# Double state buffers, an early final norm and a new step order in a decoder layer with 32 experts

### What does this kernel compute?

```python
x = layernorm(x + attn(x))              # attn: S = a*S + (1-a)*x over time; y = S @ W.T + b + conv5(x)
x = layernorm(x + mlstm(x, ctx))        # 8 heads of 64, exponential gates, 512 queries and keys
x = layernorm(x + moe(x))               # 32 experts, top 2, capacity 160 rows, and 16 small shared experts
# router: input is x and, per row, mean, std (ddof=1), min, max, l2 norm, share of |x| < 1e-6
# layernorm(x) = (x - mean(x)) / sqrt(var(x) + 1e-5); x is (8, 512, 512), float32
```

### Which lines change?

`ST` and `cv` get two buffers, and the wait of the inputs for the retention goes back one batch more; ScalarE makes the inputs early in the step, and VectorE scans and adds taps in other places of the step, in step 0 early in it. TensorE's step calls values, scores and the maxima in another order. The third norm's mean comes from the sums that VectorE accumulates while it adds the residual, and its variance from ScalarE's squares about the mean; GpSimd makes the router's sum of squares from the same numbers, where ScalarE squared the normalised rows before. The final norm starts when 30 of the 32 experts have landed: all rows are loaded, normalised (statistics on VectorE, scaling on ScalarE) and stored while expert 31 runs, and the rows that belong to the last two experts are gathered again, normalised and stored over the first ones. The gate tensors also share rows of two buffers, and some signs change sides. `retained` is now `state_scan` followed by `taps`.

```diff
-        ST = room.take(C, T)
-        cv = room.take(C, T)
+        ST = [room.take(C, T) for _ in range(2)]
+        cv = [room.take(C, T) for _ in range(2)]
...
 
-            sp.wait_ge(st_y, 32 * NE)
...
                 sp.dma_start(fin[b], src).then_inc(ld_f[b], 16)
             for b in range(NB):
-                sp.wait_ge(*fi_v.at("out", Batch(0, b)))
+                sp.wait_ge(*fi_a.at("out", Batch(0, b)))
                 sp.dma_start(out_d[b].rearrange("(a p) d -> p a d", p=P), fin[b]).then_inc(st_f, 16)
             sp.wait_ge(st_f, 16 * NB)
...
                 if s:
                     broadcast_decay(n - 1, 2)
-                    values(n - 1, 2)
-                    broadcast_decay(n - 1, 3)
+                    scores(n - 1, 3)
                 if a:
                     gates_sum(n)
-                if s:
-                    scores(n - 1, 3)
                 if r:
                     router_hidden(n - 2, 0)
+                if s:
+                    broadcast_decay(n - 1, 3)
+                if r:
                     router_stats(n - 2, a)
                     router_hidden(n - 2, 1)
                     router_hidden_stats(n - 2)
+                if s:
+                    values(n - 1, 2)
                 if a:
                     gate_columns(n)
-                if s:
-                    values(n - 1, 3)
+                    broadcast_max(n, 0)
+                    scores(n, 0)
                 if r:
                     router_logits(n - 2)
-                if a:
-                    broadcast_max(n, 0)
-                    scores(n, 0)
+                if s:
+                    values(n - 1, 3)
+                if a:
                     broadcast_max(n, 1)
                     state(n)
...
-                    act.wait_ge(*re_t.at(f"w{TB - 1}", b - 1))
-                act.activation(ST[:, c, :], xc[:, c, :], ACT.Identity, scale=a_one[:, c:c + 1])\
+                    act.wait_ge(*re_t.at(f"w{TB - 1}", b - 2))
+                act.activation(ST[b.slot][:, c, :], xc[:, c, :], ACT.Identity, scale=a_one[:, c:c + 1])\
                     .then_inc(re_a(f"u{c}"), 1)
...
 
+            def norm3_dev(b):
+                act.wait_ge(*l2_v.at("mean3", b))
+                act.wait_ge(*l2_p.at("sq", b - 1))
+                act.wait_ge(*ro_t.at("lg", b - 1))
+                for tb in range(TB):
+                    m = act.activation(junk2[:, tb, :], x2[b.slot][:, tb, :], ACT.Square, bias=nb3[:, tb:tb + 1],
+                                       accum_out=sq3[:, tb:tb + 1])
+                m.then_inc(n3_a("dev"), 1)
+
...
                 if s:
                     decays(n - 1, 2)
+                if x1:
+                    inputs(n + 1, 0)
                 if a:
                     raw_rows(n, 0)
                 if s:
                     decays(n - 1, 3)
+                if x1:
+                    inputs(n + 1, 1)
                 if a:
                     raw_rows(n, 1)
+                if x1:
+                    inputs(n + 1, 2)
+                if a:
                     raw_rows(n, 2)
+                if r:
+                    norm3_dev(n - 2)
                 if s:
                     decays(n - 1, 4)
+                if x1:
+                    inputs(n + 1, 3)
+                if a:
+                    raw_rows(n, 3)
+                if s:
+                    decays(n - 1, 5)
                 if r:
                     norm3_out(n - 2)
                 if a:
-                    raw_rows(n, 3)
-                if s:
-                    decays(n - 1, 5)
-                if r:
-                    squares(n - 2)
...
                     rows_in(e + 1)
+                if isinstance(e.t, int) and e.off == NE - 2:
+                    normalised(0, 8)
...
+                    normalised(2 * J + 8, NT - 2 * J - 8)
+
+            def normalised(first, count):
+
...
+                    m = act.activation(fin[n][:, tb, :], fin[n][:, tb, :], ACT.Identity, scale=ln_rs[n][:, tb:tb + 1],
+                                       bias=ln_nb[n][:, tb:tb + 1])
+                    if tb == TB - 1:
+                        m.then_inc(fi_a("out"), 1)
...
                     m = dve.scalar_tensor_tensor(x2[b.slot][:, tb, :], x2[b.slot][:, tb, :], rs2[:, tb:tb + 1], x1[b.slot][:, tb, :],
-                                                 ALU.mult, ALU.add)
+                                                 ALU.mult, ALU.add, accum_out=sum3[:, tb:tb + 1])
...
-            def norm3_stats(b):
+            def norm3_mean(b):
                 dve.wait_ge(*l2_v.at("sum", b))
-                for tb in range(TB):
-                    m = dve.bn_stats(bn3[:, tb, :], x2[b.slot][:, tb, :])
-                m.then_inc(l2_v("bn3"), 1)
-                dve.wait_ge(*l2_v.at("bn3", b))
-                for tb in range(TB):
-                    m = dve.bn_aggr(mv3[:, tb, :], bn3[:, tb, :])
-                m.then_inc(l2_v("aggr3"), 1)
+                dve.wait_ge(*n3_a.at(f"out{TB - 1}", b - 1))
+                dve.tensor_scalar(nb3, sum3, -1.0 / D, None, ALU.mult).then_inc(l2_v("mean3"), 1)
...
+                if first:
+                    retained(n + 1, 0)
                 if s:
...
                 if s:
                     weigh(n - 1, 1)
+                if a:
+                    norm1_stats(n, 3)
+                    norm1(n)
+                if first:
+                    retained(n + 1, 3)
+                if s:
                     head_out(n - 1, 0)
...
+                if x1:
+                    state_scan(n + 1, 0)
+                if s:
+                    weigh(n - 1, 2)
                 if r:
                     router_sparse(n - 2, 0)
...
-                    norm1_stats(n, 3)
-                    norm1(n)
-                if s:
-                    scale_queries(n - 1, 1)
+                    router_sparse(n - 2, 1)
+                if s:
+                    head_out(n - 1, 1)
                 if r:
-                    router_sparse(n - 2, 1)
                     router_extreme(n - 2, 0)
                     router_extreme(n - 2, 1)
                     router_stats(n - 2)
-                if s:
-                    weigh(n - 1, 2)
-                    head_out(n - 1, 1)
+                if x1:
+                    taps(n + 1, 0)
+                if s:
                     scale_queries(n - 1, 2)
+                    weigh(n - 1, 3)
                 if x1:
-                    retained(n + 1, 0)
-                if s:
-                    head_out(n - 1, 2)
-                    scale_queries(n - 1, 3)
-                    weigh(n - 1, 3)
+                    retained(n + 1, 1)
                 if a:
                     gates_2(n)
                     gates_3(n)
+                if s:
+                    scale_queries(n - 1, 3)
+                if a:
                     gates_4(n)
                 if x1:
-                    retained(n + 1, 1)
+                    state_scan(n + 1, 2)
+                if s:
+                    head_out(n - 1, 2)
+                if x1:
+                    taps(n + 1, 2)
                 if a:
                     gates_f(n)
                     weigh_values(n)
                     gates_g(n)
                 if x1:
-                    retained(n + 1, 2)
+                    retained(n + 1, 3)
+                if a:
+                    later_states(n)
                 if s:
                     head_out(n - 1, 3)
-                if x1:
-                    retained(n + 1, 3)
...
                 if a:
                     weigh(n, 0)
-                    later_states(n)
...
+            def statistics(first, count):
+
+                for i in range(first, first + count):
+                    n, tb = i // TB, i % TB
+                    if tb == 0:
+                        dve.wait_ge(ld_f[n], 16)
+                    m = dve.bn_stats(ln_st[n][:, tb, :], fin[n][:, tb, :])
+                    if tb == TB - 1:
+                        m.then_inc(fb_v("bn"), 1)
+                        dve.wait_ge(*fb_v.at("bn", Batch(0, n)))
...
+            def redone_statistics(r):
+
+                b = Batch(0, r)
+                dve.wait_ge(ld_r[r], 32)
+                dve.bn_stats(fx_st[r][:, 0, :], fx[r][:, 0, :])
+                dve.bn_stats(fx_st[r][0:CAP2, 1, :], fx[r][0:CAP2, 1, :]).then_inc(fx_v("bn"), 1)
+                dve.wait_ge(*fx_v.at("bn", b))
+                dve.bn_aggr(fx_mv[r][:, 0, :], fx_st[r][:, 0, :])
+                dve.bn_aggr(fx_mv[r][0:CAP2, 1, :], fx_st[r][0:CAP2, 1, :]).then_inc(fx_v("aggr"), 1)
+                dve.wait_ge(*fx_v.at("aggr", b))
+                dve.tensor_scalar(fx_rs[r], fx_mv[r][:, :, 1], LN_EPS, None, ALU.add).then_inc(fx_v("eps"), 1)
+
...
-                        rows_out(e - 1)
+                    if last and j < J:
+                        statistics(2 * j + 16, 2)
+                if isinstance(e.t, int) and e.off == NE - 2:
+                    redone_rows()
+                    statistics(0, 16)
```

(155 more changed lines are left out.)

138 lines of the change are left out of this document (59 added, 79 removed).

### What did one profiled run look like?

One profiled execution on the slowest core, in us unless ns is written; L12 is line 12 of the kernel. 1 busy time (PEld: TensorE's weight loads), 2 busy tenths in 40 slices (PEclk: granted clock), 3 DMA queues, 4 the chain that ended last, 5 costly groups with the idle time before them and its releaser, 6 DMA issues.

```text
span 1844.9 us, 28642 instructions
## 1 busy us (share of the span) xinstructions
PE 1525.6 (83%) x11076; PEld 1163.4 (63%) x11076; DVE 780.8 (42%) x1829; ACT 466.0 (25%) x1133; POOL 293.1 (16%) x373
## 2 busy tenths in 40 slices
PE   3487888988988741179999999999999999999970
PEld 1255555555555520167878888888888888888860
DVE  5548889898896759931111111111111111111118
ACT  1544745746647330010101010101010101111100
POOL 2001111111111210011212121212121212121112
PEclk9697898987989765579999999999999999999995
DMA  5022132130321117017676767676767677777519
GB/s 148 1 69 69 46 115 69 47 115 14 101 46 47 46 46 307 0 45 283 219 288 222 284 219 285 221 284 225 278 228 276 227 276 234 269 237 267 182 23 356
DMA packets 91742, 309.71 MB, mean 168 GB/s; under 512 B 42326, under 2 KB 46428, under 8 KB 82332
## 3 DMA queue, kind: packets, MB, share of 16 engines
q1 hardware_dynamic: 78876, 287.87, 41.6%
q0 software_dynamic: 12800, 20.98, 7.0%
HBM read 272.52 MB, written 36.31 MB: 167 GB/s over the span
## 4 chain that ended last, share of the span: by engine, by line
PE 72%; DVE 14%; ACT 7%; issue 5%; DMA 1%; POOL 1%; SPq 0%; POOLq 0%; DVEq 0%; ACTq 0%
PE bank L854 34%; PE banks L866 14%; PE bank L568 6%; PE banks L869 4%; PE bank L704 3%; DVE arena L1165 2%; DVE arena L1532 2%; PE banks L658 2%; PE banks L642 1%; PE bank L570 1%; ACT arena L1000 1%; DVE arena L1665 1%; ACT arena L911 1%; DVE arena L1159 1%; ACT arena L926 1%
## 5 line engine op out<-in xcount | busy, mean ns | idle before, releaser
L854 PE MATMUL bank<-arena 128*128 128x160 f32 x4608 | 636.4, 300 | 0.7 <-issue 0.7
L854 PEld LDWEIGHTS bank<-arena 128*128 128x128 f32 x4608 | 628.7, 190 | 7.3 <-issue 7.3
L1648 DVE TENSOR_TENSOR arena<-arena,bank 128x160 f32<-128x160 f32 x256 | 82.2, 321 | 798.0 <-ACT arena L1124 798.0
L1124 ACT ACTIVATE arena<-bank 128x160 f32<-128x160 f32 x288 | 87.6, 304 | 855.6 <-PE bank L854 855.6
L866 PE MATMUL banks<-arena 128*128 128x512 f32 x576 | 255.6, 598 | 9.1 <-DVE arena L1650 9.1
L1827 POOL DMA_INDIRECT acc_rows<-arena,keep x64 | 102.3, 1599 | 777.1 <-DVE arena L1638 767.3
L866 PEld LDWEIGHTS banks<-arena 128*128 128x128 f32 x576 | 106.8, 190 | 139.0 <-issue 132.8
L568 PE MATMUL bank<-arena 128*128 128x512 f32 x256 | 133.3, 669 | 58.8 <-DVE arena L1165 58.8
L568 PEld LDWEIGHTS bank<-arena 128*128 128x128 f32 x256 | 53.2, 215 | 122.4 <-issue 87.0
L1165 DVE SCALAR_TENSOR_TENSOR arena<-arena 128x512 f32<-128x512 f32 x128 | 95.8, 748 | 3.4
L1000 ACT ACTIVATE arena<-bank,arena 128x128 f32<-128x128 f32 x256 | 72.9, 372 | 46.2 <-PE bank L543 46.2
(11 more groups left out here) (236 smaller groups left out, 1635.7 us busy)
## 6 DMA issues: line engine op xcount, KB each, us to landing
arena<-in_wup SPq DMA_DIRECT2D x32, 4096.0 KB, 12.5
arena<-in_wdn SPq DMA_DIRECT2D x32, 2048.0 KB
arena<-in_aup SPq DMA_DIRECT2D x32, 512.0 KB, 11.6
arena<-in_xT SPq DMA_DIRECT2D x8, 1024.0 KB, 5.3
arena<-in_kT SPq DMA_DIRECT2D x8, 1024.0 KB, 7.4
arena<-in_v SPq DMA_DIRECT2D x32, 256.0 KB, 7.6
x_rows<-arena SPq DMA_DIRECT2D x8, 1024.0 KB, 4.4
acc_rows<-arena SPq DMA_DIRECT2D x8, 1024.0 KB, 6.9
```

The lines of the kernel that those rows point to most:

```text
L854: m = pe.matmul(u[:, g * CAP:(g + 1) * CAP], w, xeT[:, c, :], start=(c == 0), stop=(c == C - 1))
L1124: act.activation(sg[k], Ub[k][:, 0:CAP], ACT.Silu).then_inc(up_a(f"silu{j}"), 1)
L1648: dve.tensor_tensor(hact[:, j, :], sg[k], u, ALU.mult).then_inc(up_v(f"mul{j}"), 1)
```

### How fast was the old version?

| what | us |
|---|---|
| time, median of 3 runs (lowest, highest) | 1846.84 (1846.5, 1847.79) |
| the profiled execution: its own time, its span | 1846.76, 1844.9 |
| busy in the span: TensorE, VectorE, ScalarE, GpSimd | 1525.6, 780.8, 466.0, 293.1 |
| first retention matmul of two steps that follow each other | 308.97 and 383.15, so 74.18 for one step |

### What did the forecast say?

TensorE and VectorE were taken to share the bound at about 87% of a pipeline step, the rest handover. 1846.8 - 50 (43 from seven steps, 7 in step 0) - 30 + 3 gives 1770 us, range 1740 to 1802.

### Did it help?

New time over old: 0.9563, so faster.

The changed kernel takes 1765.07 us (median of 4 runs, 1763.78 to 1771.03) where the one before takes 1846.91 us in the same comparison: a ratio of 0.9563, 95% interval [0.954, 0.9585], so 82 us less. The profiled execution took 1765.73 us, with a span of 1763.9 us.

The account below looks back on a forecast made before the run.

Parts of the forecast that it names:

- the steps: Seven pipeline steps: most of TensorE's 4.1 us tap wait and 3.1 us slow first tile go, 6 us each, 43 us.
- the end: After the last row scaling: only rows of the last two experts are redone, finishing about 1814 us, 30 us less.
- the early loads: Loading the accumulated rows while the last expert runs costs the experts some 3 us.
- Step 0: First pipeline step: the next batch's taps, which came last, move ahead and save 7 us.
- Less work on VectorE: Pipeline steps: VectorE loses four third-norm statistics, 2.45 us, while ScalarE squares as often as before.
- The way to slower: ScalarE stalls for x, delaying decays 8 us in eight steps; tail's chain eats its gain; 1875 us, slower 0.03.

### Why was the prediction right, and where its reasons were not?

The main cause of the 82 us is twofold. The early final norm gives 36 us: alone it took the kernel from 1846.65 to 1810.58 us. Most of the rest comes from new orders on ScalarE, VectorE and TensorE, with two buffers, which shorten the pipeline's steps: with all of these and the early norm, but the old statistics of the third norm, the kernel took 1771.16 us, 39 less again; the new statistics are the last 6 us, to 1765.07, a difference whose intervals overlap. Within these orders, the inputs, scans and taps of the next batch, worked on early in a step, are needed: with these put back, the changed kernel took 1815.39 us, 50 more (by estimate some 11 of them for other work that then stood ahead of the last taps), and TensorE waited 7.6 us at each step's start for the last tap. That is some 5 us more than the early norm alone, so the rest of the change gains little or nothing without this move. TensorE's order is needed as much, as told below. Two buffers permit the move; by themselves they gave nothing (1846.42 us), so the retention that they no longer wait for had not held the scans back before.

The sum came within 5 us of the measured time, in part by luck: the steps gave 4 us less than forecast, the end 6 more and the early loads cost 1.6 less.

- **The end: a term that was sized too small.** The forecast was 30 us less, from a chain of scatter, gather, norm and scatter of 24 us (7, 5, 6 and 6) behind the last row scaling. The end measured 19.7 us where it took 55.7 before, so 36.0 less. The gather began 4.8 us behind the scaling (7 were taken for scatter and landing), with the first of the two scatters going out when its half is ready, at 1742.66 us, before the scaling at 1744.22; the gather took 4.3 us to the first statistics, for which 5 were taken; and statistics, root and scaling took 4.4 us to the last scatter's start, where 6 were taken. From there to the end it is 6.1 us, for which 6 were taken. The experts, beside the last of which all rows are loaded, took 1.4 us more, not 3.
- **Step 0: the size right, the reason in the main.** The taps of batch 1, moved ahead, were to give 7 us; the first retention of step 1 begins 7.2 us earlier. With the inputs, scans and taps put back it begins at 89.18 us in place of 84.72, so 4.5 of the 7.2 us hang on that move; what gave the other 2.8 was not taken apart.
- **The steps: the size nearly right, the reason half right.** Six us in each of seven steps were forecast and added up as 43 us, where seven times six is 42; steps 1 to 6 gave 5.9 each and the later ones 3.6 in all, 38.8 us. But the forecast said that TensorE's 4.1 us wait for the last tap and the 3.1 us by which its first tile is slow would mostly go, and that this is the gain. On average over three steps the wait went from 4.4 to 1.9 us, and the first tile from 5.98 us (5.47 to 6.71; the 6.71 from which the 3.1 was read is one of the slowest) to 4.83 (5.40 in two steps, 3.70 in one, where the next tile takes 3.60). That is some 3.6 us of the 5.85 us by which a step is shorter. The other part lies inside the step. And a good start of the step is not enough: with the two buffers and the new orders of ScalarE and VectorE alone, the wait was 0.7 to 1.7 us and the first tile took 3.70 us in every one of the steps 2 to 6, just as forecast, and yet a step took 87.9 us, 14 longer than before, since VectorE then waited inside it for scores.
- **The clock inside the step.** TensorE is 3.20 us less busy on the same matmuls (of which about 1.2 may be work that the trace does not show), at a granted clock of 0.95 to 0.98 (0.87 to 0.94 before), and at least 2.65 us less idle. The Trainium skill says on its page "TensorE: Matmul & The Clock Gate", in Part 1, that "the default state is throttled, and activity releases the throttle". Between kernels the traces agree in direction: with TensorE's old order in the changed kernel, a step has 16.1 us of idle time in place of 7.7, its granted clock is 0.82 to 0.88, and its matmuls are busy for 69.8 us in place of 60.4. From step to step inside one kernel the idle time in all does not tell the clock: with the third norm's statistics put back on VectorE, a step with 4.1 us idle was granted 0.90 and the next, with 8.0 us idle, 1.00. So how much of the gain the clock made, and what let it stay high, is not shown.
- **Less work on VectorE: the step that failed.** That VectorE loses the third norm's statistics, 2.45 us, was counted among the reasons for shorter steps. With the statistics back on it the changed kernel took 1771.16 us, some 6 more with intervals that overlap, and a step grew by 0.8 us, because they stand where VectorE waits for the retention's rows: its wait there falls from 12.0 to 2.7 us in three steps. And with the statistics gone but the taps late, VectorE's 62.3 us of work, 2.5 less than before, stood in steps of 75.7 us, longer than before.
- **What the prediction did not speak of: TensorE's order.** With that order alone put back the changed kernel took 1881.93 us, 117 more; with that order alone in the kernel before it took 1904.7 us, 58 more; and the new orders of ScalarE and VectorE without it, in the kernel before, took 1928.86 us, 82 more. Each engine takes its queue in order, so an early weighing on VectorE wants early scores on TensorE, and early taps push back the scaled queries that values wait for (TensorE stood 6.24 us at the values with its old order, and VectorE then 6.03 us for the scores behind them). Of the combinations that were run, only the one with all three engines' new orders gains anything in the steps, so its parts have no share of their own. The orders of ScalarE and VectorE were never run apart.
- **The way to slower did not happen.** ScalarE was feared to stall at the next batch's inputs until x has landed, for 8 us in eight steps. Its wait for that load is 1.2 us in three steps, the longest 0.7. The 1875 us named for it do not follow from its terms: 1770 with eight times 8 us and the 30 us of the end is 1864.

What stays open is how much of the 117 us each single exchange in TensorE's order is worth, and which of the moves on VectorE (the first norm's statistics moved too) the steps need; they were not tried one by one.

### What carries over to other kernels?

When several in-order queues feed each other, a new order of one engine is not a change by itself: alone, TensorE's half of this one cost 58 us and the half of ScalarE and VectorE 82 us, and together they gave 39 (1771.16 us against 1810.58, both with the early final norm and the old statistics). Before counting work taken off a busy engine as time, look for a wait at the place where that work stood; if there is one, as here, the wait can take the gain. The second buffer paid only with the move that it permits (alone 1846.42 us, no change), and a closing stage that waits for everything can begin on all rows and redo the few that change last.

### What did the runs show of the hardware that was not expected?

TensorE's time for the same matmuls differs by up to 9 us a step with the order of the work around them. The roughly 406 matmuls of a step were busy for 60.4 us in the changed kernel, 63.6 us in the one before and 69.8 us with TensorE's old order in the changed kernel, at granted clocks of 0.95 to 0.98, 0.87 to 0.94 and 0.82 to 0.88. So of the 17.8 us by which that last step is longer than the changed one (85.95 against 68.12), 9.4 us are matmul time and 8.4 us idle time; about 1.2 of the 9.4 may be idle time too, for matmuls that the changed kernel's trace does not show.

Fewer waits in all did not always mean a higher clock. With the third norm's statistics put back on VectorE, TensorE was busy for 65.36 us of a step of 69.41 us at 0.90, and for 59.40 us of the next one, of 67.42 us, at 1.00: the step with half the idle time was granted the lower clock. And in the changed kernel the same wait of 1.89 us at a step's start was followed by a first tile of 5.40 us in two steps and one of 3.70 us in another. What decides this is not shown here.
